# Recurrent attention block on eight cores: the prologue reordered, with queries ahead of keys and keys spread over all partitions

## The chip, the cores and the metric

One Trainium2 chip, eight cores. Each core computes one of the eight sequences of the batch and shares nothing with the others except the memory they read from and write to. The time is that of the slowest core, in microseconds (us). A core has a matrix engine (TensorE, PE in the rows; its weight loads are PEld), a vector engine (VectorE, DVE), a scalar engine (ScalarE, ACT), GpSimd (POOL), and SyncE (SP), which here issues every DMA.

## The reference

For each sequence of 1024 tokens and width 512, with 32 query heads on 8 key/value heads of width 16:

```python
xn = _layernorm(x, axis=-1)
q = (xn @ wq).reshape(b, s, 32, 16).transpose(0, 2, 1, 3)
k = (xn @ wk).reshape(b, s, 8, 16).transpose(0, 2, 1, 3)
v = (xn @ wv).reshape(b, s, 8, 16).transpose(0, 2, 1, 3)
q = _apply_rope(q, cos, sin)
k = _apply_rope(k, cos, sin)
...
scores = jnp.einsum('bhqd,bhkd->bhqk', q, k) / HEAD_DIM ** 0.5
scores = jnp.where(causal[None, None], scores, -jnp.inf)
out = jnp.einsum('bhqk,bhkd->bhqd', jax.nn.softmax(scores, axis=-1), v)
s = out.transpose(0, 2, 1, 3).reshape(b, s, DIM) @ wo
g = _silu(jnp.einsum('bsi,oi->bso', xn, weight * scale_weight[:, None]) + bias)
x = x + s * g
```

## The kernel before, in words

Tokens are worked on in two halves of 512. A half is four tiles `("T", t)` of 128 tokens: VectorE takes the statistics (`("LN", t)`) and normalizes (`("NORM", t)`, GpSimd raises to the power -0.5 in between), TensorE transposes, and ScalarE or, for tiles 2 and 3 (`DVE_T`), VectorE copies the result from PSUM into `xn_T`. TensorE then projects. A projection is a job of four chunks `("C", job, c)`, each over 128 of the 512 input features. `("K", hf)` is the keys, `("E", hf, i)` and `("O", hf, i)` the even and odd rotary components of half of the query heads, `("V", hf)` the values, `("F", t)` the gate, `("W..", t)` the output. All products of the prologue are float32. A chunk is issued as four strips of 32 output rows (`strips`, line 637), which run side by side. `("WT", n)` transposes the gate's weights (line 746), after ScalarE has scaled them (`SCALE`, line 1075).

Queries and keys go a long way before scores can be taken. ScalarE copies them from PSUM (`EVAC`), an engine rotates them (`ROPE`, lines 492 to 504: tile m = 0 is the keys, 1 and 2 are the two halves of the query heads), and ScalarE and VectorE or GpSimd split each float32 value into three bfloat16 parts (`PART`, line 1071, and `SPLIT`, line 512). SyncE stores each part to DRAM (`("STORE", m, part)`, line 531) and loads it back in another layout into `k_stack` (`KLOAD`, line 541) and `q_stack` (`QLOAD`, line 560), one group of four query heads at a time. A load waits until the stores that it reads have landed. SyncE works through one list in order, so a load that waits also holds back every store behind it.

Key tile 0 holds 64 rows (8 heads of 8 components) by 512 tokens for even and odd apart, so the vector operations on it use 64 of 128 partitions.

For each group s of four heads (s = 0 to 15) TensorE first finds the row maxima (`("A", s, i)`, lines 716 and 721), which VectorE reduces (line 824), splits (`m_parts`, lines 942 to 949) and hands back through `("M", s)` and an `MLOAD`. Then 96 slots z follow, each with four score products (`("ST", z, h)`, `st` in the rows), ScalarE's exponentials (line 1119) and the weighted sums (`("PV", z)`, `o_ps`). The remaining projections and the maxima of later groups are spread over the slots by a table. The prologue ends where the first `ST` begins. `("A", 0, 0)` is the first product that needs keys and queries from DRAM. From there on the prologue has chunks of `F` woven with `A` of groups 0 and 1.

The order of TensorE's work is the list `ORDER = PROLOGUE + slots + TAIL`. The other engines' orders are written out by hand for the prologue. `place_weights` (ScalarE, lines 1023 and 1030) rearranges the columns of `wk` and `wq` into `w_qk`.

## Time and profile before

| | |
|---|---|
| time, median of 3 runs (lowest, highest) | 353.2 us (350.98, 353.5) |
| the profiled execution's own time, and its span (slowest core) | 352.83 us, 351.1 us |
| spans of the eight cores | 345.8 to 351.1 us |
| busy: PE, PEld, DVE, ACT, POOL | 91%, 49%, 78%, 60%, 37% |
| DMA: bytes, read from and written to HBM | 24.02 MB, 16.90 MB, 6.03 MB |
| the chain that ended last: PE, DVE, DMA, issue | 56%, 29%, 7%, 4% |

The span is from the first to the last instruction of a core. The profiled execution took 1.7 us more than its span. PE is busy for nearly the whole of the slots, less so in the prologue: the page's row of forty slices (8.8 us each) begins with 5, 6, 9, 9, 9, 5, 9 and 8 tenths for PE.

### The profile page before, as it was taken

How to read it: one execution, taken by the hardware profiler on the slowest of the kernel's cores; microseconds unless marked ns; L12 is line 12 of the kernel's file. 1: busy time of each engine (PE TensorE's matmuls, PEld its weight loads, DVE VectorE, ACT ScalarE, POOL GpSimd, SP SyncE). 2: the span in 40 equal slices, each digit the busy share in tenths (PEclk: the TensorE clock that was granted, in tenths of full speed). 3: DMA queues.
4: the chain of work that ended last, by engine and by line, in shares of the span. 5: the costliest groups of instructions: out<-in, count | busy, mean ns of one | idle time of the engine just before them, and what ended most of it. 6: DMA issues, size and time to landing. Idle time of an engine off the chain costs nothing.

```text
span 351.1 us, 13836 instructions; the slowest of 8 cores (345.8 to 351.1 us)
## 1 busy us (share of the span) xinstructions
PE 318.9 (91%) x6078; PEld 171.2 (49%) x6078; DVE 275.2 (78%) x513; ACT 210.8 (60%) x452; POOL 128.6 (37%) x142
## 2 busy tenths in 40 slices
PE   5699959898888988999899999999999999999994
PEld 4332625455555566445453565556545454544440
DVE  2658837885899999999899897887999999950126
ACT  1545321274475745656479476476777869698950
POOL 2304666440798768622120221320302020203342
PEclk9998978999999999999999999999999999999998
DMA  6996764364013305231030020120000000000003
GB/s 190 283 251 120 187 138 111 116 152 120 3 48 66 78 6 176 59 119 25 3 95 3 5 78 2 39 74 3 34 4 4 2 4 4 3 3 2 2 6 119
DMA packets 15922, 24.02 MB, mean 68 GB/s; under 512 B 3774, under 2 KB 10038, under 8 KB 15670
## 3 DMA queue, kind: packets, MB, share of 16 engines
q1 hardware_dynamic: 15862, 23.14, 24.8%
q8 instruction: 48, 0.79, 0.9%
q14 instruction: 12, 0.10, 0.1%
HBM read 16.90 MB, written 6.03 MB: 65 GB/s over the span
## 4 chain that ended last, share of the span: by engine, by line
PE 56%; DVE 29%; DMA 7%; issue 4%; ACT 2%; SPq 1%; DVEq 0%
PE pp L637 23%; DVE mp L824 18%; PE st L637 12%; PE o_ps L792 11%; PE pp L716 5%; DVE m_parts L947 3%; DMA k_parts<-parts 2%; DMA x_t<-x 2%; DMA q_parts<-parts 2%; PE pp L739 1%; DVE m_parts L942 1%; DVE xn L878 1%; ACT probs L1119 1%; PE pp L721 1%; DVE m_rest L944 1%
## 5 line engine op out<-in xcount | busy, mean ns | idle before, releaser
L1119 ACT ACTIVATE probs<-st 128x512 f32<-128x512 f32 (+3 forms) x384 | 169.1, 495 | 83.1 <-PE st L637 81.2
L824 DVE TENSOR_REDUCE mp<-pp 128x1 f32<-128x512 f32 (+3 forms) x297 | 182.6, 651 | 24.1 <-PE pp L721 15.1
L637 PE MATMUL st<-q_stack,k_stack 99*32 99x512 bf16 (+3 forms) x1536 | 131.6, 327 | 1.5 <-ACT probs L1119 1.4
L1188 POOL TENSOR_SCALAR_AFFINE_SELECT probs<-probs 128x512 f32<-128x512 f32 x64 | 40.6, 635 | 112.8 <-ACT probs L1119 112.7
L792 PE MATMUL o_ps<-probs,v_ones 128*32 128x512 f32 (+3 forms) x704 | 74.5, 483 | 1.6 <-issue 1.6
L637 PEld LDWEIGHTS st<-q_stack,k_stack 99*32 99x32 bf16 x1536 | 53.9, 96 | 42.4 <-ACT probs L1119 25.6
L716 PE MATMUL pp<-k_stack,q_stack 96*32 96x352 bf16 (+10 forms) x916 | 65.6, 276 | 5.0 <-DVE mp L824 4.7
L637 PE MATMUL pp<-k_stack,q_stack 96*32 96x512 bf16 x512 | 52.0, 381 | 1.3 <-DVE mp L824 1.0
L721 PE MATMUL pp<-k_stack,q_stack 128*32 128x128 bf16 (+1 forms) x976 | 49.9, 200 | 0.0
L716 PEld LDWEIGHTS pp<-k_stack,q_stack 96*32 96x32 bf16 x916 | 31.6, 96 | 32.6 <-DVE mp L824 15.9
L637 PE MATMUL pp<-xn_T,w_qk 128*32 128x512 f32 (+1 forms) x352 | 43.2, 596 | 1.4 <-DVE mp L824 0.8
L721 PEld LDWEIGHTS pp<-k_stack,q_stack 128*32 128x32 bf16 x976 | 31.4, 97 | 18.4 <-issue 14.7
L637 PE MATMUL pp<-w_f,xn_T 128*32 128x512 f32 x256 | 35.2, 622 | 0.4 <-DVE mp L824 0.4
L637 PE MATMUL pp<-w_o,a_T 128*32 128x512 f32 x256 | 33.5, 593 | 0.2
L462 POOL TENSOR_TENSOR a_pair<-xn,r_sum 128x256 f32<-128x256 f32 x15 | 9.3, 621 | 52.5 <-DVE r_sum L885 52.5
L792 PEld LDWEIGHTS o_ps<-probs,v_ones 128*32 128x32 f32 x704 | 24.0, 110 | 7.4 <-issue 2.3
L637 PEld LDWEIGHTS pp<-k_stack,q_stack 96*32 96x32 bf16 x512 | 15.9, 95 | 19.2 <-DVE mp L824 9.3
L637 PEld LDWEIGHTS pp<-xn_T,w_qk 128*32 128x32 f32 x352 | 11.7, 115 | 14.9 <-issue 11.4
L1071 ACT CAST parts<-ev 128x1024 bf16<-128x1024 f32 (+1 forms) x12 | 12.5, 1041 | 8.7 <-POOL ev L504 5.4
L924 DVE SCALAR_TENSOR_TENSOR y_f<-pp,gate 128x512 f32<-128x512 f32 x3 | 2.1, 693 | 17.6 <-PE pp L637 17.6
L878 DVE STREAM_TRANSPOSE xn<-o_sb 128x512 f32<-128x512 f32 (+1 forms) x17 | 11.4, 668 | 4.7 <-ACT o_sb L1093 4.7
L1132 POOL TENSOR_TENSOR rstd<-mean_var,minus_half 128x1 f32<-128x1 f32 x8 | 5.4, 678 | 24.1 <-DVE mean_var L853 24.1
(79 smaller groups left out, 288.9 us busy)
## 6 DMA issues: line engine op xcount, KB each, us to landing
q_stack<-q_parts SPq DMA_DIRECT2D x16, 192.0 KB, 3.4
q_parts<-parts SPq DMA_DIRECT2D x3, 768.0 KB, 5.0
x_t<-x SPq DMA_DIRECT2D x8, 256.0 KB, 9.6
q_stack<-q_parts SPq DMA_DIRECT2D x16, 128.0 KB, 3.4
out<-x_t SPq DMA_DIRECT2D x8, 256.0 KB, 2.1
probs<-L_attn_wq SPq DMA_DIRECT2D x1, 1024.0 KB, 11.8
cos_sin<-rope_q SPq DMA_DIRECT2D x2, 512.0 KB, 9.0
probs<-L_ffn_weight SPq DMA_DIRECT2D x1, 1024.0 KB, 13.5
```

The lines of the kernel that those rows point to most:

```text
L462: queue.tensor_tensor(blocks(a_pair[:, pair % 2, :], cols)[:, :, side * HD:(side + 1) * HD], blocks(o_t[:, n % 2, :], cols)[:, :, 0:HD], r ...
L637: mm = nc.tensor.matmul(to[j:j + 32, :], stationary[:, j:j + 32], moving, start=start, stop=stop)
L716: nc.tensor.matmul(to[j:j + STRIP, 0:own], q_stack[0:DATA_ROWS, n % QBUF, one], k_stack[0:DATA_ROWS, first // HALF, g, 0:own], start=True, ...
L721: mm = nc.tensor.matmul(to[j:j + STRIP, own:width], q_stack[:, n % QBUF, one], k_stack[:, first // HALF, g, None, own:own + STRIP].to_broa ...
L792: mm = nc.tensor.matmul(o_ps[32 * h:32 * h + 32, first:first + n], v_ones[:, kt, s % KV, :], probs[:, z % PBUF, h, 0:n], start=(kt == 0), ...
L824: nc.vector.tensor_reduce(mp[:, n % 2, h:h + heads, column], got[:, 0:heads * width].rearrange("p (h k) -> p h k", h=heads), AX.X, ALU.max ...
L878: nc.vector.transpose(o_t[:, n % 2, cols], o_sb[:, n % 2, cols]).then_inc(o_turned, 1)
L947: nc.vector.tensor_copy(m_parts[:, 1, :, :], m_rest[:, :, :]).then_inc(m_step, 1)
L1071: nc.scalar.copy(parts[rows, n % 2, part, :, :], ev[rows, n % 2, :, :]).then_inc(part_copied[n], 1)
L1119: nc.scalar.activation(probs[:, z % PBUF, h, 0:n], st[:, unit % ST_BANKS, 0:n], ACT.Exp).then_inc(exp_done, 1)
L1132: nc.gpsimd.tensor_tensor(rstd[:, t:t + 1], mean_var[:, t, 1:2], minus_half[:, :], ALU.pow).then_inc(rstd_done, 1)
L1188: nc.gpsimd.affine_select(out=probs[:, z % PBUF, :, 0:P], in_=probs[:, z % PBUF, :, 0:P], pattern=[[0, R], [1, P]], compare_op=ALU.is_ge, ...
```

## The change

The diff touches the prologue, and the shape of the key tiles in both halves.

- Input features are taken from the 512 in strides of four instead of in blocks of 128 (`"(p c) n"` for the weights). The rows of `wk` and `wv` in DRAM are then 2 KB a partition instead of four of 512 B. The transposes of `xn` and of the gate's weights read every fourth column.
- Loads: `wv` goes ahead of x tiles 2 and 3, `wq` is loaded in two halves of 256 columns, and `wk` follows the first of them.
- TensorE: values of tiles 0 and 1 between the transposes, then E and O of the first query heads, then the keys, then E and O of the other heads. The prologue's jobs except K (`WHOLE_TILE`) are issued as one product of 128 output rows instead of four strips.
- Keys: PSUM and all later tiles hold the first 256 tokens in partitions 0 to 63 and the last 256 in 64 to 127, so `ROPE`, `PART` and `SPLIT` of keys have 128 rows and half the columns. Storing a part takes two DMAs with rows of 512 B instead of one with rows of 1 KB. This holds for the second half's keys too.
- `KFIRST` loads two of the eight key heads ahead, `KLOAD` the other six later. Groups 0 and 1 wait for `KFIRST` alone.
- VectorE normalizes tile 1 before it asks for tile 2, takes the statistics of tiles 4 to 7 ahead of the rotations, and does all four splits. GpSimd's splits of query tile 2 go between the gates.

```diff
+W_ORDER = (0, 1, 4, 2, 3)
...
-_k = [("C", ("K", 0), c) for c in range(2 * NC)]
-PROLOGUE = ([("T", 0), ("T", 1)] + _k[:K_A] + [("T", 2)] + _k[K_A:K_B] + [("T", 3)] + _k[K_B:]
-            + projection([("E", 0, 0), ("O", 0, 0), ("E", 0, 1), ("O", 0, 1)])
-            + [("WT", 0), ("WT", 1)] + projection([("V", 0)]) + [("WT", 2), ("WT", 3)] + projection([("F", 0)])
+_v = projection([("V", 0)])
+PROLOGUE = ([("T", 0), ("T", 1), ("T", 2), _v[0], ("T", 3), _v[1]]
+            + projection([("E", 0, 0), ("O", 0, 0), ("K", 0), ("E", 0, 1), ("O", 0, 1)]) + _v[2:]
+            + [("WT", t) for t in range(HT)] + projection([("F", 0)])
...
+WHOLE_TILE = [("E", 0, 0), ("O", 0, 0), ("E", 0, 1), ("O", 0, 1), ("V", 0), ("F", 0)]
...
-        def tile_rows(m):
-            return slice(0, KROWS if m % 3 == 0 else P)
+        def tile_columns(m):
+            return slice(0, KCOLS if m % 3 == 0 else HALF)
...
+                    for half in range(2 if i == 0 else 1):
+                        rows = slice(half * KROWS, (half + 1) * KROWS) if i == 0 else slice(0, P)
+                        cols = slice(half * KCOLS, (half + 1) * KCOLS) if i == 0 else slice(0, HALF)
+                        sp.dma_start(dst[c, :, :, cols].rearrange("c e p t -> p (c e) t"),
+                                     parts[rows, n % 2, c, :, tile_columns(n)].rearrange("p c e t -> p (c e) t")).then_inc(
+                                         stored[n][c.start], 16)
...
+                elif kind in ("KLOAD", "KFIRST"):
+                    src = k_parts[n].rearrange("c e (i h) t -> c (e i) h t", i=8)
                     first_row = (0, 3 * HD, 5 * HD)
+                    heads = slice(0, FIRST_HEADS) if kind == "KFIRST" else slice(0 if n else FIRST_HEADS, KV)
...
+                            sp.wait_ge(done, 32)
                         rows = slice(first_row[c], first_row[c] + HD * (3 - c))
-                        sp.dma_start(k_stack[rows, n].rearrange("r h t -> r (h t)"),
-                                     src[0:3 - c].rearrange("c r t -> r c t")).then_inc(k_loaded[n], 16)
+                        sp.dma_start(k_stack[rows, n, heads].rearrange("r h t -> r (h t)"),
+                                     src[0:3 - c, :, heads].rearrange("c r h t -> r c (h t)")).then_inc(
+                                         k_first if kind == "KFIRST" else k_loaded[n], 16)
...
             for t in range(2):
-                sp.dma_start(x_t[:, t, :], x[t * P:(t + 1) * P, :]).then_inc(x_loaded[t], 16)
-            sp.dma_start(raw_k, wk.rearrange("(c p) n -> p c n", p=P)).then_inc(wk_loaded, 16)
+                load_x(t)
+            sp.dma_start(w_v[:, :, :], wv.rearrange("(p c) n -> p c n", c=NC)).then_inc(wv_loaded, 16)
             for t in range(2, HT):
-                sp.dma_start(x_t[:, t, :], x[t * P:(t + 1) * P, :]).then_inc(x_loaded[t], 16)
-            sp.dma_start(raw_q, wq.rearrange("(c p) n -> p c n", p=P)).then_inc(wq_loaded, 16)
-            sp.dma_start(cos_sin[0:KROWS, 1, :, :], rope_k[0]).then_inc(table_loaded[1], 16)
-            sp.dma_start(cos_sin[:, 0, :, :], rope_q[0]).then_inc(table_loaded[0], 16)
-            for t in range(HT, NT):
-                sp.dma_start(x_t[:, t, :], x[t * P:(t + 1) * P, :]).then_inc(x_loaded[t], 16)
+                load_x(t)
+            for hh in range(2):
+                cols = slice(hh * 2 * P, (hh + 1) * 2 * P)
+                sp.dma_start(raw_q[:, :, cols], wq.rearrange("(p c) n -> p c n", c=NC)[:, :, cols]).then_inc(
+                    wq_loaded[hh], 16)
+                if hh == 0:
+                    sp.dma_start(raw_k, wk.rearrange("(p c) n -> p c n", c=NC)).then_inc(wk_loaded, 16)
+                    for t in range(HT, NT):
+                        load_x(t)
+            sp.dma_start(cos_sin[:, :, :], rope_q[0]).then_inc(table_loaded[0], 16)
+            sp.dma_start(cos_sin_k[:, :, :], rope_k[0]).then_inc(table_loaded[1], 16)
             with nc.allow_non_contiguous_dma(reason="512 scales, once"):
                 sp.dma_start(scale_c[:, :], wscale.rearrange("(c p) -> p c", p=P)).then_inc(wf_loaded, 16)
             sp.dma_start(raw_f, wf.rearrange("(c p) n -> p c n", p=P)).then_inc(wf_loaded, 16)
-            sp.dma_start(w_v[:, :, :], wv.rearrange("(c p) n -> p c n", p=P)).then_inc(wv_loaded, 16)
             sp.dma_start(bias_bc[:, :], wbias.rearrange("(a n) -> a n", a=1).to_broadcast([P, D])).then_inc(
                 bias_loaded, 16)
...
-            for name in ([("KEDGE", 0), ("QEDGE", 0), ("STORE", 0, 0), ("STORE", 0, 1), ("KLOAD", 0, (2, 1)), ("STORE", 0, 2), ("STORE", 1, 0),
-                          ("KLOAD", 0, (0,)), ("STORE", 1, 1), ("QLOAD", 0, (0,)), ("STORE", 1, 2), ("QLOAD", 0, (1, 2)),
-                          ("KEDGE", 1), ("QEDGE", 1)]
+            for name in ([("KEDGE", 0), ("QEDGE", 0), ("STORE", 1, 0), ("STORE", 0, 0), ("STORE", 1, 1), ("KFIRST", 0, (2,)),
+                          ("QLOAD", 0, (0,)), ("STORE", 0, 1), ("STORE", 1, 2), ("STORE", 0, 2), ("KFIRST", 0, (1,)),
+                          ("QLOAD", 0, (1, 2)), ("KFIRST", 0, (0,)), ("KEDGE", 1), ("QEDGE", 1), ("KLOAD", 0)]
...
+            def whole(to, stationary, moving, start, stop):
+                return nc.tensor.matmul(to, stationary, moving, start=start, stop=stop)
...
+                elif kind == "K":
                     if start:
-                        pe.wait_ge(w_placed, 2 if kind == "K" else 3 + tile)
-                    mm = strips(pp[:, bank, tokens], w_qk[:, c % NC, tile, :], xn_T[:, c % NC, tokens], start, stop)
+                        pe.wait_ge(w_placed, W_ORDER.index(4) + 1)
+                    e = c // 2
+                    for i in range(c % 2 * 2, c % 2 * 2 + 2):
+                        for half in range(2):
+                            for j in range(0, KROWS, STRIP):
+                                mm = nc.tensor.matmul(
+                                    pp[half * KROWS + j:half * KROWS + j + STRIP, bank, e * KCOLS:(e + 1) * KCOLS],
+                                    w_qk[:, i, 4, e * KROWS + j:e * KROWS + j + STRIP],
+                                    xn_T[:, i, half * KCOLS:(half + 1) * KCOLS], start=i == 0, stop=i == NC - 1)
...
+                        pe.wait_ge(k_first, 48)
+                        if n >= FIRST_HEADS:
+                            for i in range(hf + 1):
+                                pe.wait_ge(k_loaded[i], 48)
...
-                        mm = nc.tensor.transpose(pp[:, bank, c * P:(c + 1) * P], xn[:, n % 2, c * P:(c + 1) * P],
-                                                 ident[:, :])
+                        mm = nc.tensor.transpose(pp[:, bank, c * P:(c + 1) * P], xn[:, n % 2, c::NC], ident[:, :])
...
+                        mm = nc.tensor.transpose(pp[:, bank, c * P:(c + 1) * P], raw_f[:, c, n::NC], ident[:, :])
...
-            side(("LN", 0))
-            for t in range(1, HT):
-                side(("LN", t, 0))
-                side(("NORM", t - 1))
-                side(("LN", t, 1))
-            side(("NORM", HT - 1))
+            for t in range(0, HT, 2):
+                side(("LN", t))
+                side(("LN", t + 1, 0))
+                side(("NORM", t))
+                side(("LN", t + 1, 1))
+                side(("NORM", t + 1))
             run([("T", 2), ("T", 3)], [])
-            for name in ([("ROPE", 0, i) for i in range(3)] + [("LN", 4), ("SPLIT", 0, 0)]
-                         + [("ROPE", 1, i) for i in range(3)]
-                         + [("LN", 5), ("SPLIT", 1, 0), ("LN", 6), ("SPLIT", 1, 1)]):
+            for t in range(HT, NT):
+                side(("LN", t))
+            for i in range(3):
+                side(("ROPE", 1, i))
+            dve.wait_ge(roped[1], 5)
+            for name in ([("ROPE", 0, i) for i in range(3)] + [("SPLIT", 1, 0), ("SPLIT", 0, 0), ("SPLIT", 1, 1), ("SPLIT", 0, 1)]):
                 side(name)
-            run([("WT", 0), ("WT", 1)], [])
-            side(("LN", 7))
-            run([("WT", 2), ("WT", 3)], [])
+            run([("WT", t) for t in range(HT)], [])
...
-            place_weights(4)
             side(("T", 0))
             side(("T", 1))
-            for tile in range(4):
+            for tile in W_ORDER:
                 place_weights(tile)
-            for name in [("EVAC", ("K", 0)), ("EVAC", ("E", 0, 0)), ("PART", 0, 0), ("EVAC", ("O", 0, 0)), ("PART", 0, 1),
-                         ("SCALE", 0), ("SCALE", 1), ("EVAC", ("E", 0, 1)), ("SCALE", 2), ("PART", 1, 0), ("SCALE", 3),
-                         ("PART", 1, 1), ("EVAC", ("O", 0, 1)), ("EVAC", ("V", 0)), ("PART", 2, 0), ("TANH", 0),
-                         ("PART", 2, 1), ("TANH", 1), ("TANH", 2)]:
+            for name in [("EVAC", ("E", 0, 0)), ("EVAC", ("O", 0, 0)), ("EVAC", ("K", 0)), ("PART", 1, 0),
+                         ("SCALE", 0), ("PART", 0, 0), ("SCALE", 1), ("PART", 1, 1), ("PART", 0, 1), ("SCALE", 2),
+                         ("SCALE", 3), ("EVAC", ("E", 0, 1)), ("EVAC", ("O", 0, 1)), ("EVAC", ("V", 0)), ("TANH", 0), ("PART", 2, 0),
+                         ("TANH", 1), ("PART", 2, 1), ("TANH", 2)]:
...
-            power(4)
-            side(("SPLIT", 0, 1))
-            power(5)
+            for t in range(HT, NT):
+                power(t)
             for i in range(3):
                 side(("ROPE", 2, i))
-            for t in (6, 7):
-                power(t)
-            for part in range(2):
-                side(("SPLIT", 2, part))
             for t in range(HT - 1):
                 side(("G", t))
+                if t < 2:
+                    side(("SPLIT", 2, t))
```

TensorE, from the start of the program, before (`xn` in a row is a transpose, `w_qk` a chunk of K, E or O, `w_v` one of V, `w_f` one of F):

```order
L739 MATMUL pp<-ident,xn 128x128 x8
L637 MATMUL pp<-xn_T,w_qk 32x256 x4
L739 MATMUL pp<-ident,xn 128x128 x4
L637 MATMUL pp<-xn_T,w_qk 32x256 x4
L739 MATMUL pp<-ident,xn 128x128 x4
L637 MATMUL pp<-xn_T,w_qk 32x256 x24
L637 MATMUL pp<-xn_T,w_qk 32x512 x64
L746 MATMUL pp<-ident,probs 128x128 x8
L637 MATMUL pp<-w_v,xn_T 32x128 x64
L746 MATMUL pp<-ident,probs 128x128 x8
L637 MATMUL pp<-w_f,xn_T 32x512 x16
```

and after the change:

```order
L784 MATMUL pp<-ident,xn 128x128 x12
L667 MATMUL pp<-w_v,xn_T 128x128 x4
L784 MATMUL pp<-ident,xn 128x128 x4
L667 MATMUL pp<-w_v,xn_T 128x128 x4
L667 MATMUL pp<-xn_T,w_qk 128x512 x8
L707 MATMUL pp<-xn_T,w_qk 32x256 x32
L667 MATMUL pp<-xn_T,w_qk 128x512 x8
L667 MATMUL pp<-w_v,xn_T 128x128 x8
L790 MATMUL pp<-ident,probs 128x128 x16
L667 MATMUL pp<-w_f,xn_T 128x512 x4
```

The values' first half now lies between the transposes, the two 512-column query jobs lie ahead of the keys (the row of 32x256), and each query chunk is one row of 128x512 where it was four of 32x512.

SyncE, from the first store of keys or queries on, before (`split1`, `part_copied1` stand for parts of query tile 1, `stored0_2` for the landing of part 2 of key tile 0):

```order
L531 DMA k_parts<-parts 64x2x512 [waits part_copied0] x2
L541 DMA k_stack<-k_parts 16x4096 [waits stored0_0]
L541 DMA k_stack<-k_parts 32x1x4096 [waits stored0_1,stored0_0]
L531 DMA k_parts<-parts 64x2x512 [waits split0]
L531 DMA q_parts<-parts 128x2x512 [waits part_copied1]
L541 DMA k_stack<-k_parts 48x1x4096 [waits stored0_2,stored0_1,stored0_0]
L531 DMA q_parts<-parts 128x2x512 [waits part_copied1]
L560 DMA q_stack<-q_parts 48x1x2048 [waits stored1_0]
L531 DMA q_parts<-parts 128x2x512 [waits split1]
L560 DMA q_stack<-q_parts 32x1x2048 [waits stored1_1]
L560 DMA q_stack<-q_parts 16x2048 [waits stored1_2]
```

and after the change, from the second store of queries on (a store of queries and the two DMAs of the keys' first part stand ahead of these):

```order
L544 DMA q_parts<-parts 128x2x512 [waits part_copied1]
L557 DMA k_stack<-k_parts 16x1024 [waits stored0_0]
L577 DMA q_stack<-q_parts 48x1x2048 [waits stored1_0]
L544 DMA k_parts<-parts 64x2x256 [waits part_copied0]
L544 DMA k_parts<-parts 64x2x256
L544 DMA q_parts<-parts 128x2x512 [waits split1]
L544 DMA k_parts<-parts 64x2x256 [waits split0]
L544 DMA k_parts<-parts 64x2x256
L557 DMA k_stack<-k_parts 32x1x1024 [waits stored0_1,stored0_0]
L577 DMA q_stack<-q_parts 32x1x2048 [waits stored1_1]
L577 DMA q_stack<-q_parts 16x2048 [waits stored1_2]
L557 DMA k_stack<-k_parts 48x1x1024 [waits stored0_2,stored0_1,stored0_0]
```

The last stores of queries and keys now stand behind one wait for `stored0_0` and one for `stored1_0`, and no longer behind a wait for `stored0_2`. Four stores of keys have become two DMAs each, and the last load ahead of the first maxima is one of keys.

VectorE, the normalizations of tiles 0 and 1 (line 848 is the statistics, 860 the normalization), before:

```order
L848 BN_STATS stats<-x_t 128x6
L860 TENSOR_SCALAR xn<-x_t,mean_var,rstd 128x512
L851 BN_AGGR mean_var<-stats 128x2
L853 TENSOR_SCALAR mean_var<-mean_var 128x1
L848 BN_STATS stats<-x_t 128x6
L860 TENSOR_SCALAR xn<-x_t,mean_var,rstd 128x512
```

and after:

```order
L891 BN_STATS stats<-x_t 128x6
L903 TENSOR_SCALAR xn<-x_t,mean_var,rstd 128x512
L894 BN_AGGR mean_var<-stats 128x2
L896 TENSOR_SCALAR mean_var<-mean_var 128x1
L903 TENSOR_SCALAR xn<-x_t,mean_var,rstd 128x512
L891 BN_STATS stats<-x_t 128x6
```

The normalization of tile 1 no longer stands behind the statistics of tile 2.

## Rows read from the trace of the kernel before

**Rows 1.** Spans and mean granted TensorE clock of three cores.

```profile
core 4: 351.1 us, clock 0.978
core 5: 346.1 us, clock 0.975
core 6: 345.8 us, clock 0.979
```

**Rows 2.** The chain of waits, 42 to 72 us, core 4: start, us, what.

```profile
40.34 6.18 DMA q_parts<-parts
...
46.54 2.86 DMA q_stack<-q_parts
```

**Rows 3.** TensorE in order of time, core 4: start, us, what [idle before].

```profile
17.23 18.89 PE L637 MATMUL pp<-xn_T,w_qk 128*32 128x256 f32 x176
36.19 1.25 PE L746 MATMUL pp<-ident,probs 128*128 128x128 f32 x8
...
49.64 0.27 PE L716 MATMUL st<-k_stack,q_stack 96*32 96x32 bf16 x3 [3.92 <-DMA q_stack<-q_parts]
...
68.14 0.38 PE L637 MATMUL st<-q_stack,k_stack 99*32 99x512 bf16 x1
```

**Rows 4.** DMA issues in order of time, core 4: start, us of issuing.

```profile
34.76 0.59 SPq L531 DMA_DIRECT2D k_parts<-parts  x1
35.44 0.55 SPq L531 DMA_DIRECT2D q_parts<-parts  x1
38.49 0.57 SPq L541 DMA_DIRECT2D k_stack<-k_parts  x1
39.10 0.58 SPq L531 DMA_DIRECT2D q_parts<-parts  x1
...
45.42 1.46 SPq L560 DMA_DIRECT2D q_stack<-q_parts  x2
```

**Rows 5.** Windows of 2 us, core 4: busy of PE, PEld, DVE, ACT, POOL, granted clock, DMA.

```profile
50.00:52.00 2.00, 2.00 (x31) 0.64 (x21) 1.29 (x2) 0.35 (x1) 0.00 (x0) 0.50 1.16 186
```

**Rows 6.** TensorE, cores 5 and 6: first maximum, and first score product.

```profile
47.52 0.27 PE L716 MATMUL st<-k_stack,q_stack 96*32 96x32 bf16 x3 [2.08 <-DMA q_stack<-q_parts]
...
65.24 0.38 PE L637 MATMUL st<-q_stack,k_stack 99*32 99x512 bf16 x1
...
48.24 0.22 PE L716 MATMUL st<-k_stack,q_stack 96*32 96x32 bf16 x3 [3.54 <-DMA q_stack<-q_parts]
...
64.73 0.38 PE L637 MATMUL st<-q_stack,k_stack 99*32 99x512 bf16 x1
```

**Rows 7.** VectorE in order of time, core 4.

```profile
10.74 0.53 DVE L860 TENSOR_SCALAR xn<-x_t,mean_var,rstd 128x512 f32<-128x512 f32 x1
...
13.70 2.00 DVE L860 TENSOR_SCALAR xn<-x_t,mean_var,rstd 128x512 f32<-128x512 f32 x1 [0.67 <-POOL rstd L1132]
...
17.34 0.69 DVE L836 COPY xn_T<-pp 128x512 f32<-128x512 f32 x1 [1.05 <-PE pp L739]
...
22.69 1.22 DVE L498 TENSOR_TENSOR ev<-ev,cos_sin 64x1024 f32<-64x1024 f32 x1
...
28.51 0.69 DVE L492 TENSOR_TENSOR turn<-ev,cos_sin 128x512 f32<-128x512 f32 x1 [0.84 <-ACT ev L1058]
...
29.84 3.04 DVE L498 TENSOR_TENSOR ev<-ev,cos_sin 128x1024 f32<-128x1024 f32 x1
```

**Rows 8.** ScalarE by line and shape, 0 to 60 us, core 4: count, busy us, mean ns, idle before.

```profile
L1030 ACT COPY w_qk<-probs 128x512 f32<-128x512 f32 x4 | 4.0, 1073 | 1.9 <-DMA probs<-L_attn_wq 1.9
L1075 ACT ACTIVATE probs<-probs,scale_c 128x512 f32<-128x512 f32 x4 | 2.8, 715 | 0.0
```

**Rows 9.** GpSimd, then VectorE, in order of time, core 4, in the slots.

```profile
93.57 2.38 POOL L498 TENSOR_TENSOR ev<-ev,cos_sin 64x1024 f32<-64x1024 f32 x1
...
97.89 1.85 DVE L942 TENSOR_SCALAR m_parts<-mp 128x16 bf16<-128x16 f32 x1
...
100.94 1.52 DVE L947 CAST m_parts<-m_rest 128x16 bf16<-128x16 f32 x1
```

104 lines of the change are left out of this document (54 added, 50 removed).

## The prediction, made before the changed kernel was run

> **What bounds the kernel now.** I read the spans of the cores first. Core 4 is the slowest at 351.1 us, cores 5 and 6 take 346.1 and 345.8 [rows 1]. All do the same work, so some 5 us of the slowest core's time are not in the work itself. The chain of waits through the prologue says where: TensorE stands still until the first query group has come back from DRAM. A store of query parts is issued at 40.34 and has landed 6.18 us later, the load behind it takes 2.86, and the first maximum starts at 49.64 [rows 2, 3]. TensorE had been idle for 3.92 us by then [rows 3], so its own work ended at 45.7. In the DMA issues the reader sees a queue that works in order: the store at 39.10 stands directly behind a load of keys at 38.49, which waited for a store of 34.76. That is 3.7 us for a landing, and a store of queries stood behind it [rows 4].
>
> The idle time has a second price. At 50 us the granted clock is 0.50, the lower of its two levels (1.2 GHz) [rows 5]. From first maximum to first score product core 4 takes 18.5 us [rows 3]. Core 5, idle for 2.08, takes 17.7. Core 6, idle for 3.54, takes 16.5 [rows 6]. Behind the first score product the three take nearly the same: 283.0, 280.9 and 281.1 (span less that start). So what the change does to the start of the maxima, and to the idle time ahead of it, should reach the end almost whole.
>
> **The change, part by part, on core 4.**
>
> *Normalization and E, O ahead of K.* Today tile 1's normalization waits for tile 2's statistics and comes at 10.74 [rows 7]. The queue now has one such instruction less behind tile 2's arrival, some 0.5 us by the same row. The load ahead of x tiles 2 and 3 keeps its size but has 2 KB rows; I give that 0.5 (0 to 1, the rows have no price for it). Tile 3's normalization keeps its 2.00 us (0.53 for the first such row) [rows 7]: GpSimd's fill of `v_ones` still follows its power of tile 3. Its copy, at 17.34 before, then ends at 17.0 instead of 18.0. From 17.23 TensorE needs 18.89 us for 22 groups of four strips [rows 3], of which six are of 256 columns: 19 full chunks, 0.99 us each. E and O of the first heads, eight chunks, end at 24.9 (17.0 + 8 x 0.99), and with ScalarE's copy VectorE starts to rotate them at 25.5, at 28.51 today [rows 7].
>
> *Rotation.* One multiplication over 1024 columns takes 3.04 us at 29.84 and 1.22 at 22.69 with half the rows [rows 7]. The time follows columns, not rows. The long one lies beside a GpSimd split of keys, which moves to VectorE, so 1.8 us are saved. With its other four operations (0.69 each [rows 7]) query tile 1 is rotated by 29.6, and its first part is stored at 30.7 instead of 35.44 [rows 4]. Keys (K ends at 28.9, 12 chunks from the start, and is copied by 29.5) are rotated by 31.7 in half the columns, and their first part is stored at 32.2. From there three more copies and four splits alternate; the last part is ready near 36, well before today's last store of queries at 40.34 [rows 2].
>
> *The SyncE list.* Now the wait decides. The two stores of keys' part 0 are out at 33.4. With 3.7 us for a landing [rows 4] the list goes on at 37.1: load of keys, load of queries, two stores, the store of queries' last part, two stores. At 0.6 each [rows 4] this puts that store at 39.5 and keys' last at 40.7. Landing took 6.18 [rows 2], with a load of all eight key heads just ahead, now of two; 3.7 is the other end, and I take the middle, 4.9: 44.4. Then comes the load of queries and, last, of keys, 45.0 plus 2.9 [rows 2]. **The maxima start at 47.9 instead of 49.64: 1.7 us** (0.5 to 3.5). The second DMA for each key part costs 0.6 of issue three times, counted above. On that the Trainium skill speaks against the change ("DMA: Bandwidth & Descriptors", Rules for kernel authors): two transfers to disjoint partition halves share the same engines and should be one. By that rule the split brings nothing back on the DMA side; with one DMA for each part the store would lie at 38.3 and the start 1.2 us sooner.
>
> *TensorE as cover.* 20 chunks from 17.0 end at 36.9. The values left are eight products; 16 transposes at 1.25/8 us [rows 3] take 2.5; values 2.3 by twice a weight load of 0.145 each (estimated from the same row); F(0) 3.7, as four chunks at 0.93. TensorE is done at 45.4 and idles 2.5 us. That is like core 5 (2.08), so from maxima to scores I take its 17.7 instead of 18.5: **0.8 us** (0 to 2.0, core 6) [rows 3, 6].
>
> *Keys of the second half.* On GpSimd 64x1024 took 2.38 [rows 9]; 128x512 should take half. Seven such operations, 11.8 us, become 5.9. Beside them VectorE's sixteen-column operations last 1.85 and 1.52, though each is tiny. **I take 1.0 us** (0 to 3.0, both removed).
>
> *Transposes reading every fourth column.* No row has this on TensorE. The nearest: ScalarE's rearranging copy of 512 elements takes 1.073, its contiguous one 0.715 [rows 8], half as much again. On transposes of 0.156 [rows 3] that is 0.3 us a tile. T(3) lies on the path, and T(4) to T(7) lie in the first slots, where TensorE is the bound: 1.5 at most, nothing at least. **I take -0.6.** The Trainium skill ("SBUF — State Buffer", Door 1: The DMA port swizzle) has lines of 16 bytes and a penalty for each access that crosses to a new one, which a stride of four float32 does each time. By that rule the cost is sure, by the row on ScalarE it is likely; I keep the middle.
>
> *At nothing:* whole products instead of strips. Today's transposes load 128 columns and multiply in 0.156 us each, and the product of a full chunk lasts far longer, so the loads lie beneath it. GpSimd's later splits of query tile 2: their store stands behind group 0's `MLOAD`, near 63 us. The six key heads loaded later are needed by group 2 in the slots.
>
> **Sum.** 1.7 + 0.8 + 1.0 - 0.6 = 2.9. The profiled execution's own time is 352.8 (351.1 of span), 0.4 under the median of the runs, 353.2. **352.8 - 2.9 = 349.9 us.**
>
> **Rivals.**
>
> *A, the clock stays up.* If keys land as early as their bound the idle time shrinks below 2 us and no core falls to the lower level. Core 6 did without it even at 3.54, so it is partly luck of when. Then 16.5 instead of 17.7 from maxima to scores on all cores, and a start at 46.9: 2.2 more, 347.7 us.
>
> *B, the list eats the gain.* If the first loads still fill the DMA engines when the keys' first part is stored, it lands at 38.5 or later, and every later store moves with it. The maxima start at 49.6. Only the slots' part remains, 1.0 - 0.6: 352.4 us. For it: loads are as many bytes, and one wait holds three stores that were ready. Against: today's DMA is quiet at the time of the store of 34.76, which landed in 3.7 [rows 4].
>
> *C, slower: the weight loads of whole products show.* A float32 chunk has two weight loads. If each of 0.145 us stands alone instead of beneath the product, the 16 chunks of E and O and the four of F(0) take 5.8 us more, E and O of the first heads end 2.3 later, and TensorE is done at 51.2, after which the maxima start, 1.6 later than today. With the slots' part halved and half of the clock's gain lost, 352.8 + 1.6 - 0.5 + 0.6 = 354.5 us. It decides from 2.5 us of exposed loads on, 0.06 a load. Against it: 0.156 a transpose leaves no room for load and product in turn at the lower speed of a float32 product.
>
> **How the numbers follow.** The forecast 0.42, A 0.26, B 0.22, C 0.10. One per cent, about what a measurement of this kernel can tell from no change, is 3.5 us: below 349.7 or above 356.7. A is faster, and under half of the forecast's own spread (347.3 to 352.0); B is within 1%, and so is C unless it is as bad again. That gives 0.45, 0.50 and 0.05. The range for eight in ten goes from 346.3, beyond A, to 353.3, leaving out C and the lowest start.
>
> **What would show it.** In the profile after: T(1) transposed near 8 us; queries' first part stored ahead of keys' near 31; the last store of queries at 39.5; the first maximum at 47.9 after 2 to 3 us of idle; first score product near 65.5; transposes of T(4) to T(7) at 0.65 us a tile or at 0.95; a chunk of E at 0.86 to 1.06 us as a whole product. It is wrong if TensorE, and not a DMA, ends the wait for the first maximum, or if the gain up to the first score product is not seen again at the end.

## The result, and the profile after

The changed kernel takes 349.74 us (median of 20 runs, 347.92 to 353.85), the kernel before 352.88 (20 runs beside them, 349.75 to 355.56). The ratio is 0.9919, 95% interval 0.9898 to 0.9939: 0.8% faster, and 349.9 was forecast. The ratio leaves out slow runs, which lie over 1.5% above the fastest of their kernel (two of the changed kernel's). The sum came out through errors of both signs, though, and one of its steps failed. The first rows of after are the spans of its slowest core and of two others.

```profile
core 1: 347.5 us, clock 0.978
core 2: 341.2 us, clock 0.984
...
core 6: 346.7 us, clock 0.979
```

All cores do the same work, so the middle of the eight is steadier than the slowest. Each column below is the median over the eight cores of one profiled execution; the prediction's own numbers were for core 4.

| | before | after | forecast |
|---|---|---|---|
| TensorE done ahead of the first maximum | 45.0 | 42.9 | 45.4 |
| first maximum starts | 49.2 | 45.6 | 47.9 |
| from there to the first score product | 17.7 | 20.0 | 17.7 |
| from there to the end of the span | 281.5 | 278.4 | 0.4 less |

So 3.6 us were gained up to the first maximum, 2.3 given back up to the first score product, and 3.1 gained in the slots. The slowest core, which sets the time, gained less than the middle: its span went from 351.1 [rows 1] to 347.5, and the mean over the cores from 348.6 to 343.9.

TensorE of the slowest core of after, core 1, in order of time (start, us, what, idle before):

```profile
15.72 7.37 PE L667 MATMUL pp<-xn_T,w_qk 128*128 128x512 f32 x16
23.02 4.41 PE L707 MATMUL pp<-xn_T,w_qk 128*32 128x256 f32 x64
27.36 7.64 PE L667 MATMUL pp<-xn_T,w_qk 128*128 128x512 f32 x16
34.84 1.95 PE L667 MATMUL pp<-w_v,xn_T 128*128 128x128 f32 x16
...
39.11 3.60 PE L667 MATMUL pp<-w_f,xn_T 128*128 128x512 f32 x8
...
47.07 0.27 PE L761 MATMUL st<-k_stack,q_stack 96*32 96x32 bf16 x3 [4.37 <-DMA k_stack<-k_parts]
...
62.69 0.28 PE L777 MATMUL pp<-ident,m_parts 128*32 128x128 bf16 x2 [2.73 <-DVE m_parts L992]
...
69.10 0.40 PE L662 MATMUL st<-q_stack,k_stack 99*32 99x512 bf16 x3
```

These answer to [rows 3]. TensorE is done at 42.7 and then waits for keys, no longer for queries; this core waits 4.37 us, the others 0 to 4.2. A second wait of 2.73 us is new in its size (1.4 on core 4 before; in after 1.6 to 2.9 on six of the other cores): it ends with VectorE's `m_parts`, the split maxima of group 0. The DMA issues of the same core, which answer to [rows 4]:

```profile
29.05 0.39 SPq L544 DMA_DIRECT2D q_parts<-parts  x1
31.29 1.32 SPq L544 DMA_DIRECT2D k_parts<-parts  x2
32.85 0.39 SPq L544 DMA_DIRECT2D q_parts<-parts  x1
36.81 0.34 SPq L557 DMA_DIRECT2D k_stack<-k_parts  x1
37.19 0.60 SPq L577 DMA_DIRECT2D q_stack<-q_parts  x1
...
39.12 0.58 SPq L544 DMA_DIRECT2D q_parts<-parts  x1
...
41.71 1.18 SPq L577 DMA_DIRECT2D q_stack<-q_parts  x2
43.00 0.54 SPq L557 DMA_DIRECT2D k_stack<-k_parts  x1
```

The list stands still from 33.2 to 36.8 for the landing of keys' part 0; behind it wait three parts that are ready. The chain of waits of core 1 has that landing, the last load, and then two VectorE instructions of sixteen columns:

```profile
31.99 4.80 DMA k_parts<-parts
...
43.00 4.03 DMA k_stack<-k_parts
...
58.87 1.19 DVE m_parts L985
60.09 2.05 DVE m_rest L987
```

Beside those two, GpSimd in order of time (the addition of a gate, then `SPLIT` of query tile 2):

```profile
58.75 1.27 POOL L1191 TENSOR_TENSOR gate<-gate,y_f 128x512 f32<-128x512 f32 x1
59.98 2.12 POOL L519 TENSOR_TENSOR parts<-ev,parts 128x1024 bf16<-128x1024 f32 x1
```

Each small instruction ends with the GpSimd operation it started beside: 60.06 against 60.02, and 62.13 against 62.10. Where nothing is beside them they take 0.17 us. And the wait has a price of its own. Windows of core 1 (busy time of PE, PEld, DVE, ACT and POOL, granted clock, DMA share, GB/s):

```profile
47.00:50.00 3.00, 2.93 (x49) 1.42 (x53) 1.31 (x3) 0.93 (x2) 0.21 (x1) 0.50 1.18 187
...
60.00:63.00 3.00, 0.31 (x9) 0.22 (x13) 2.44 (x4) 0.00 (x0) 2.10 (x2) 0.89 0.00 0
63.00:66.00 3.00, 3.00 (x48) 1.27 (x52) 1.72 (x4) 0.63 (x1) 1.29 (x2) 0.54 0.02 4
```

The clock is at its lower level twice: behind the wait for keys, as before [rows 5], and again from about 62 us, behind the wait for the split maxima. Cores 4, 5 and 7, which had waited at most 1.1 us for keys, have the second stretch alone, and core 2 has neither.

Core 6 is the exception. Its four small instructions take 0.17 to 0.18 us each and TensorE does not wait for them, but it had stood still ahead of a chunk of `F`, for a reason that the profile does not show:

```profile
55.37 1.01 PE L662 MATMUL pp<-w_f,xn_T 128*32 128x512 f32 x1 [2.97 <-issue]
```

That core still took 19.8 us from first maximum to first score product, and 280.9 behind it, with a wait of 2.5 us for a DMA of `m_rows` that no other core has in that size. Cores 0, 2 and 3 have such standstills of 1.4, 0.5 and 0.6 us, so the small instructions don't account for all of the 2.3 us; what causes the standstills stays open.

In the slots most of the gain lies at one place. Up to 20 us behind the first score product the kernels run alike, but for single waits on single cores (0.5 to 1.6 us on four cores before, 0.2 to 2.5 on three after). Before, TensorE of every core then waits (core 4):

```profile
91.23 0.23 PE L732 MATMUL pp<-ident,m_parts 128*32 128x128 bf16 x2 [1.21 <-DVE m_parts L949]
...
103.11 0.28 PE L716 MATMUL pp<-k_stack,q_stack 96*32 96x128 bf16 x4 [0.69 <-DVE mp L824]
103.79 1.06 PE L637 MATMUL pp<-xn_T,w_qk 128*32 128x512 f32 x8 [0.26 <-DVE mp L824]
```

After, these waits, 2.2 us in all, are gone on every core; the next ones (0.92 + 0.51 + 0.28 some 41 us behind the first score product) are in both. Followed from exponential to exponential, in the middle of the cores, the changed kernel is 2.7 us ahead from some 40 us behind the first score product on, and gains another 0.35 near 190 us. VectorE beside the first of them, before and after (core 4; core 1):

```profile
88.86 1.00 DVE L947 CAST m_parts<-m_rest 128x16 bf16<-128x16 f32 x1
```

```profile
88.07 0.32 DVE L990 CAST m_parts<-m_rest 128x16 bf16<-128x16 f32 x1
```

The instruction is the same, but GpSimd's rotation of keys beside it takes 0.73 us instead of 1.28.

### The profile page after: what moved, and what is told of

It is laid out like the page before. It is cut to its first block, busy times and chain, and to the rows that moved or that the text cites. A ratio compares the mean times of both kernels' runs of the same rounds, so it can differ in the third digit from the quotient of the medians.

```text
span 347.5 us, 13486 instructions; the slowest of 8 cores (341.0 to 347.5 us)
## 1 busy us (share of the span) xinstructions
PE 319.7 (92%) x5894; PEld 177.2 (51%) x5894; DVE 270.7 (78%) x514; ACT 207.7 (60%) x449; POOL 119.5 (34%) x141
## 4 chain that ended last, share of the span: by engine, by line
PE 59%; DVE 28%; DMA 4%; issue 3%; SPq 2%; ACT 2%; POOL 0%; DVEq 0%; ACTq 0%
PE pp L662 20%; DVE mp L867 16%; PE st L662 13%; PE o_ps L835 11%; PE pp L761 5%; PE pp L667 2%; PE pp L707 2%; DVE m_parts L990 2%; DMA x_t<-x 2%; DVE m_rest L987 1%; DMA k_parts<-parts 1%; DVE xn L921 1%; ACT probs L1161 1%; DMA k_stack<-k_parts 1%; PE pp L766 1%
## 5 line engine op out<-in xcount | busy, mean ns | idle before, releaser
L761 PE MATMUL pp<-k_stack,q_stack 96*32 96x352 bf16 (+9 forms) x916 | 66.0, 277 | 4.2 <-DVE mp L867 4.0
L662 PE MATMUL pp<-w_f,xn_T 128*32 128x512 f32 x224 | 33.4, 645 | 0.4 <-DVE mp L867 0.4
L1128 ACT ACTIVATE gate<-y_f 128x512 f32<-128x512 f32 x8 | 5.0, 629 | 23.3 <-DVE y_f L950 23.3
L662 PE MATMUL pp<-xn_T,w_qk 128*32 128x512 f32 x128 | 17.8, 593 | 0.5 <-DVE mp L867 0.5
L667 PE MATMUL pp<-xn_T,w_qk 128*128 128x512 f32 x32 | 15.0, 624 | 0.1
L1199 POOL TENSOR_TENSOR x_t<-x_t,gate 128x512 f32<-128x512 f32 x6 | 7.6, 1279 | 12.3 <-DVE gate L967 12.3
## 6 DMA issues: line engine op xcount, KB each, us to landing
probs<-L_ffn_weight SPq DMA_DIRECT2D x1, 1024.0 KB, 18.3
```

The lines of the kernel that those rows point to most:

```text
L662: mm = nc.tensor.matmul(to[j:j + 32, :], stationary[:, j:j + 32], moving, start=start, stop=stop)
L667: return nc.tensor.matmul(to, stationary, moving, start=start, stop=stop)
L761: nc.tensor.matmul(to[j:j + STRIP, 0:own], q_stack[0:DATA_ROWS, n % QBUF, one], k_stack[0:DATA_ROWS, first // HALF, g, 0:own], start=True, ...
L1199: nc.gpsimd.tensor_tensor(x_t[:, n, :], x_t[:, n, :], part, ALU.add).then_inc(added, 1)
```

## Experiments

Theory: the gain is paid back where GpSimd's operations hold up VectorE's smallest ones, and the same mechanism, the other way round, gave the gain in the slots. Rivals: the clock after the first wait; GpSimd's sum instead of the length of one operation; other parts of the change.

In all of these runs the kernel before took 359.8 to 360.6 us, not 353: many cores were granted 0.81 of the clock for some 160 us, until about 182 us after their start in every profile that shows it. So only ratios, and rows at the same granted clock, are compared. Where spans are averaged over all cores, the runs are those with every core's mean clock near 0.9. The first four experiments ran beside each other on one chip, the next four on the same chip later, the last four on another.

**Splits ahead of the gates.**

```diff
-            for t in range(HT - 1):
-                side(("G", t))
-                if t < 2:
-                    side(("SPLIT", 2, t))
+            for part in range(2):
+                side(("SPLIT", 2, part))
+            for t in range(HT - 1):
+                side(("G", t))
```

> The changed kernel with one part undone: GpSimd does both splits of query tile 2 ahead of the gates, and ScalarE's second copy of that tile goes back ahead of the second tanh. Theory (the split of query tile 2 now lies beside group 0's four 16-column vector operations, lines 985 to 992, and TensorE waits for them): these four take about 2.2 us from first to last instead of 3.7, TensorE's wait ahead of M(0) falls from 2.7 to 1.4 us, the second stretch at half clock (3.4 us on four of eight cores) is gone, and from first maximum to first score product it takes 18 us instead of 20. Time: 1.5 to 2.5 us under the changed kernel, ratio to the kernel before 0.985 to 0.988. Rival (the stretch grew for another cause, the bank order or the clock): the wait stays above 2 us or the stretch stays near 20 us; ratio 0.992.

ScalarE's second copy of the tile moves with them. Ratio 0.9902 (0.9879 to 0.9925), short of the 0.985 to 0.988 expected. TensorE's wait for the split maxima fell to 0 to 0.5 us, and no core has a stretch at 0.50 behind it. From first maximum to first score product it took 18.0 to 19.6 us, at a granted clock of 0.81; the run of the stores below, which leaves GpSimd's order alone, took 19.9 to 21.4 there at the same clock. The mechanism is shown.

**The same, and gate 1 waits for group 0's first small operation.**

```diff
+                if t == 1:
+                    pool.wait_ge(m_step, SPLITS[0])
                 side(("G", t))
```

> The same as the last, and further: both of ScalarE's copies of query tile 2 go ahead of the first tanh, and GpSimd's gate of tile 1 waits until group 0's maxima are split. Nothing of GpSimd is then beside the four 16-column operations. Theory: they take 0.9 us in all, TensorE waits less than 1 us ahead of M(0), no second stretch at half clock; 1.2 us below the last run, ratio 0.981 to 0.985. Rival: the gate that was put off is needed by the sum y_f of tile 3 and stalls VectorE there; then no better than the last run.

Both of ScalarE's copies of query tile 2 lie ahead of the first tanh. Ratio 0.9889 (0.9865 to 0.9914), short of the 0.981 to 0.985 expected, and not to be told from the last run's. VectorE's four small operations on core 3:

```profile
55.93 0.18 DVE L985 TENSOR_SCALAR m_parts<-mp 128x16 bf16<-128x16 f32 x1
56.14 0.18 DVE L987 SCALAR_TENSOR_TENSOR m_rest<-mp,m_parts 128x16 f32<-128x16 f32 x1
56.35 0.18 DVE L990 CAST m_parts<-m_rest 128x16 bf16<-128x16 f32 x1
56.56 0.18 DVE L992 TENSOR_TENSOR m_parts<-m_rest,m_parts 128x16 bf16<-128x16 f32 x1
```

0.8 us from first to last on every core, up to 3.8 in the changed kernel, and TensorE does not wait. Six cores took 17.0 to 17.5 us from first maximum to first score product.

Averaged over all cores, the span is 352.3 us here, 353.1 in the last run, 354.7 in the run of the stores and 356.7 in the kernel before (each within 0.4). One part of the gain is paid back later: behind the first score product it is 289.2 us here and 288.5 in the run of the stores. The two go alike to 0.1 us until some 115 us behind it, and the 0.6 us arise where the granted clock rises from 0.81 to full. That rise comes near 182 us whatever the kernel has done by then, so a core that began its slots sooner has more of them at the lower clock.

**All stores ahead of the loads.**

```diff
-            for name in ([("KEDGE", 0), ("QEDGE", 0), ("STORE", 1, 0), ("STORE", 0, 0), ("STORE", 1, 1), ("KFIRST", 0, (2,)),
-                          ("QLOAD", 0, (0,)), ("STORE", 0, 1), ("STORE", 1, 2), ("STORE", 0, 2), ("KFIRST", 0, (1,)),
+            for name in ([("KEDGE", 0), ("QEDGE", 0), ("STORE", 1, 0), ("STORE", 0, 0), ("STORE", 1, 1), ("STORE", 0, 1),
+                          ("STORE", 1, 2), ("STORE", 0, 2), ("KFIRST", 0, (2,)), ("QLOAD", 0, (0,)), ("KFIRST", 0, (1,)),
```

> The changed kernel with all six stores of keys and of query tile 1 ahead of every load on SyncE's list. Theory (three stores that are ready by 35 us stand behind the wait for keys' first part, which costs 2 to 3 us): the last store goes out near 36 us instead of 40, and the first maximum starts 1.5 to 2.5 us sooner than in the changed kernel (median of the cores 45.6). As TensorE's own work ends at 42.5, the gain ends at about 43.5. Time 1 to 2 us under the changed kernel. Rival (the DMA engines are the limit, not the list): the stores land as late, and the first maximum stays within 0.5 us of 45.6; ratio 0.992.

Ratio 0.9899 (0.988 to 0.9918). First maxima at 44.1 to 46.0, TensorE idle for 0 on seven cores and 1.7 on one. What follows took 19.9 to 21.4 us, with 2.4 of waiting for the split maxima on seven cores: the start is better, the place that gives it back is untouched.

**GpSimd's fill of `v_ones` ahead of its powers.**

```diff
+            nc.gpsimd.memset(v_ones..., 1.0).then_inc(consts, 1)
             for t in range(HT):
                 power(t)
...
-            nc.gpsimd.memset(v_ones..., 1.0).then_inc(consts, 1)
```

> The changed kernel with GpSimd's fill of v_ones ahead of its first power instead of behind its fourth. Theory (the fill holds up VectorE's normalization of tile 3, 2.00 us instead of 0.55): that row falls to 0.55, tile 3 is transposed 1.4 us sooner, E and O start up to 1.4 us sooner, limited by ScalarE's placing of wq near 13.5 us, and the first maximum comes 0.7 to 1.4 us sooner. Time about 0.7 us under the changed kernel, ratio 0.990. Rival: DMA landings set the first maximum whatever the start; ratio 0.992.

Ratio 0.997 (0.9942 to 0.9998), where 0.990 was expected and the run of the stores beside it has 0.9899. The changed kernel itself did not run beside it, so how much the edit loses is not shown; the gain that was expected did not come. Tile 3's normalization takes 0.55 instead of 2.00, but TensorE transposes tile 3 hardly earlier: at 13.0 in the middle of the cores, against 13.3 in the run of the stores (core 0):

```profile
11.33 1.91 PE L667 MATMUL pp<-w_v,xn_T 128*128 128x128 f32 x8
13.03 1.04 PE L784 MATMUL pp<-ident,xn 128*128 128x128 f32 x4
```

It is busy with the values of tile 0 until then. E starts at 15.1 in the middle of the cores, against 15.7, and TensorE's work ahead of the first maximum ends at 44.3, against 44.8: of the 1.4 us forecast 0.5 arrive, as the long normalization was mostly hidden. Two cores have a stretch at 0.50 behind each of the two waits, and from first maximum to first score product it took 20.6 to 23.7; why this edit should bring that about stays open.

**The changed kernel itself, and three edits of it.** Of these four no ratio is given, as most runs had some cores at 0.9. Compared are the spans of cores whose mean clock was above 0.965, over all runs.

> The changed kernel itself, beside the four single edits of it, on the chip of these runs. On the chip of the result it took 0.992 of the kernel before; every theory expects 0.992 within 0.003 again, gates of the first tiles multiplied ahead of GpSimd's splits, 2.2 to 3.8 us from the first to the last of VectorE's sixteen-column operations ahead of group 0's split maxima, and TensorE idle for 1.6 to 2.9 us behind them on most cores.

The changed kernel: mean 344.8 us over 40 cores, the kernel before 347.7 over 44, 0.992 again. Here 278.3 to 279.3 us lie behind the first score product.

**The clock kept up** by 70 extra products.

```diff
-                for _ in range(WARM if op == ("T", 0) else 0):
+                for _ in range(WARM if op == ("T", 0) else 70 if op == ("A", 0, 0) else 0):
```

> Extra work, used by nothing: 70 products of 128 columns in bfloat16 on TensorE right ahead of the wait for the first maximum (30 of them take 3.38 us at the lower level ahead of the first transpose, so 70 take some 4 us at the higher). Theory: the idle time ahead of the first maximum costs twice, by itself and by the granted clock of 0.50 that follows it. Then the maxima start no earlier (47 us on a core that waited 4.4 us, up to 1.5 later on one that waited less than 2), the granted clock stays up from there to the first score product, that stretch takes 2 to 3 us less on cores that were idle for over 3, and the whole comes to 1 to 2 us less than the changed kernel. Rival: the clock falls in a later idle time anyway (the 2.2 to 2.9 us ahead of the split maxima), so the time stays within 0.3 us or grows by up to 1.5.

Mean 344.6 over 48 cores: no difference. Windows of core 1:

```profile
46.00:50.00 4.00, 2.04 (x56) 1.23 (x60) 1.54 (x3) 0.21 (x1) 0.00 (x0) 1.00 1.01 211
...
58.00:62.00 4.00, 1.17 (x34) 0.79 (x38) 3.50 (x5) 0.00 (x0) 2.65 (x2) 0.71 0.04 13
62.00:66.00 4.00, 4.00 (x36) 1.47 (x32) 1.32 (x3) 0.63 (x1) 2.54 (x2) 0.50 0.18 51
```

Here the clock stays up behind the first wait and falls behind the second, which is 3.28 us on every core; seven of the eight cores have a stretch at 0.50 there, and core 2 has one at 49.0 as well. The rival is right: whoever wants the clock must remove both waits. The one core without a fall took 18.1 us from first maximum to first score product, the others 19.2 to 21.2.

**Strips instead of whole products.**

```diff
-WHOLE_TILE = [("E", 0, 0), ("O", 0, 0), ("E", 0, 1), ("O", 0, 1), ("V", 0), ("F", 0)]
+WHOLE_TILE = []
```

> The whole products of E, O, V and F(0) turned back into four strips of 32 columns each. Prediction's step: whole products cost and give nothing, so the first maximum starts within 0.5 us of the changed kernel's and the whole time within 0.7. Rival: whole products are what ended TensorE's prologue at 42.7 us instead of the 45.4 forecast, as the stretch at a granted clock of 0.81 is 8.7 to 9.1 us on some cores with them and 14.3 to 15.1 on all cores before; then TensorE's last product ahead of the first maximum ends 1 to 2.5 us later, the idle time behind it shrinks by as much, and the first maximum of cores that hardly waited starts 1 to 2 us later, 0.5 to 1 us in the whole time.

Mean 345.9 over 28 cores, 1.1 more, give or take 1.1. On the four cores at full clock in both profiles TensorE is done at 40.7 to 42.1 with strips, 40.3 to 41.6 without, half a microsecond. That lies beneath a wait in both. Whole products may bring a little; it can't be told from nothing here.

**GpSimd's work on the later keys doubled in count.**

```diff
+                if m == 3:
+                    queue.tensor_tensor(spare[:, 0, :], ev[:, b, 0, cols], table[:, 1, :], ALU.mult)
+                    queue.tensor_tensor(spare[:, 1, :], ev[:, b, 1, cols], table[:, 0, :], ALU.mult)
...
```

> Extra work: each of GpSimd's seven operations on the keys of the second half (five of the rotation, two splits) has a twin of the same size ahead of it that writes to a spare tile, so that GpSimd spends on these keys what it spent before the change (11.8 us) and not 6.6; the layout over 128 partitions and all else stay. Theory: the 3.1 us gained between the first score product and the end came from GpSimd and VectorE taking turns less; then 2 to 3 us of them are lost again, and TensorE's idle time within 40 us behind the first score product is back at 3 to 4 us from 0.3. Rival: they came from something else (projections ahead of their time, or the weights' layout), and the time stays within 0.7 us of the changed kernel's.

Mean 344.2 over 34 cores, and 278.6 us (median of eight cores, two at 279.9 and 280.4) behind the first score product; without it 278.7. The theory as I had put it there, that GpSimd's sum counts, fell. Two rows of core 4, VectorE's and GpSimd's, show why:

```profile
82.08 0.32 DVE L1001 CAST m_parts<-m_rest 128x16 bf16<-128x16 f32 x1
```

```profile
81.63 0.73 POOL L501 TENSOR_TENSOR spare<-ev,cos_sin_k 128x256 f32<-128x256 f32 x1
82.32 0.72 POOL L502 TENSOR_TENSOR spare<-ev,cos_sin_k 128x256 f32<-128x256 f32 x1
```

The small operation ends (82.40) with the short one beside it (82.36) and goes through between two of them.

**The same work, longer operations.**

```diff
+                    queue.tensor_tensor(fold(turn[:, mine, 0, :]), fold(ev[:, b, 0, :]), twice(1),
+                                        ALU.mult).then_inc(roped[m], 1)
...
-            cols, b = tile_columns(m), m % 2
+            cols, b = (slice(0, HALF) if m == 3 else tile_columns(m)), m % 2
```

> Extra work: each of GpSimd's seven operations on the keys of the second half runs over twice the columns in one instruction (the upper half of each tile holds numbers that nothing uses, the table is read twice), so that each lasts as long as before the change: 1.28 us where it took 0.73, 2.1 to 2.4 where it took 1.2. This gives GpSimd the same total as twins of the same size gave it, which hardly moved the span behind the first score product (278.6 in the middle of the cores against 278.7). Theory now: it is the length of a single GpSimd operation that counts, since a sixteen-column operation of VectorE that starts beside one ends only with it. Then TensorE's idle times of the kernel before come back, 1.2 us ahead of group 1's split maxima and 0.7 + 0.3 some 12 us later, and the span behind the first score product is 280.5 to 281.5 on cores whose clock is up; the time is 2 us over the changed kernel's. Rival: the gain there came from something else; it stays at 278 to 279.3.

Ratio 0.9979 (0.9947 to 1.0011), no gain left that can be told. TensorE, VectorE and GpSimd of core 2:

```profile
91.49 0.23 PE L801 MATMUL pp<-ident,m_parts 128*32 128x128 bf16 x2 [0.48 <-DVE m_parts L1016]
```

```profile
89.48 0.63 DVE L1014 CAST m_parts<-m_rest 128x16 bf16<-128x16 f32 x1
...
90.63 0.71 DVE L1016 TENSOR_TENSOR m_parts<-m_rest,m_parts 128x16 bf16<-128x16 f32 x1
```

```profile
88.81 1.28 POOL L502 TENSOR_TENSOR turn<-ev,cos_sin_k 128x512 f32<-128x512 f32 x1
90.04 1.27 POOL L504 TENSOR_TENSOR turn<-ev,cos_sin_k 128x512 f32<-128x512 f32 x1
```

VectorE's hold-ups are back, both ending with a GpSimd operation, and the wait ahead of group 1's split maxima with them, on all eight cores. GpSimd's seven operations sum to 11.7 us, less than the 13 of the fourteen short ones, which brought no wait. TensorE's wait is 0.48 us and not 1.2, and the pair 12 us later is absent, presumably as TensorE's own work lasts longer at 0.81 of the clock and covers more. Followed through the slots, the run is level with the run of the stores until 18 us behind the first score product, and 0.6 us behind it from 25 to 115 us; the rise of the clock then hides half of that (288.8 us against 288.5 in all). So the hold-ups and the wait are shown to come from the length of one operation. Their full size at full clock was not shown (2 us were expected), and the slots explain only a small part of this ratio; the changed kernel did not run beside it, so the rest stays open.

**GpSimd's long operations in halves**, for query tiles 2, 4 and 5. The multiplication over 1024 columns in `ROPE` is halved in the same way as `SPLIT`, which is shown.

```diff
-            queue.tensor_tensor(left, ev[:, b, :, cols], parts[:, b, part, :, cols],
-                                ALU.subtract).then_inc(split[m], 1)
+            for e in range(2 if m in (2, 4, 5) else 1):
+                both = slice(e, e + 1) if m in (2, 4, 5) else slice(0, 2)
+                made = queue.tensor_tensor(left[:, both], ev[:, b, both, cols], parts[:, b, part, both, cols],
+                                           ALU.subtract)
+            made.then_inc(split[m], 1)
```

> GpSimd's operations over 1024 columns on query tiles 2, 4 and 5 (one of the rotation and two splits for each, 2.1 to 2.4 us) each in two of 512 columns; same work, more instructions. By the theory that a small operation of VectorE waits for the end of the one GpSimd operation beside it, the longest of VectorE's sixteen-column operations ahead of group 0's split maxima falls from 2.0 to 1.1 us, the four of them from 3.7 to 2.6, and TensorE's idle time there from 2.8 to 1.6; the 0.9 + 0.5 us some 41 us behind the first score product shrink to 0.3. The time is 1 to 2 us under the changed kernel's. Rival: what counts is GpSimd's sum; then VectorE is held up by the next piece again, and the time stays within 0.5.

Ratio 0.9927 (0.9898 to 0.9956), against 0.9979 for the long ones beside the same runs of the kernel before. The longest of the four small operations takes 1.1 us, the four together 2.75 on six cores, and TensorE waits 1.43 there. Behind the first score product it is 286.8 us against 288.5 in the run of the stores; the difference arises 43 to 80 us behind it, where tiles 4 and 5 are rotated and split (up to there the two agree to 0.02 us), and three waits of TensorE there (0.26, 0.26 and 0.52 us) are gone. Same work on GpSimd, shorter operations, less time: it is the length. Averaged over all cores the span is 352.6 us against 355.7 with the long operations (within 0.5 and 0.3) and 356.5 in the kernel before; part of that is the keys' own extra length in the run of long operations.

**Short operations, and splits ahead of the gates.** The two edits together.

> The short operations, and with them the order of the earlier run that had no split of query tile 2 beside VectorE's sixteen-column operations (both splits ahead of the gates, gate 1 only behind group 0's first small operation). Theory: the stretch from the first maximum to the first score product takes 17 to 19 us where TensorE did not wait for the maxima, against 19.9 in the changed kernel, TensorE waits 0 ahead of the split maxima, and the span behind the first score product keeps its 278 to 279.5. The time is 347.5 to 349, 1 to 2 us under the changed kernel's. Rival: what is gained ahead of the first score product is lost in the slots (281 there, as on the one core of the changed kernel whose small operations went undisturbed), and the time is the changed kernel's.

Ratio 0.9863 (0.983 to 0.9896). Both gains stand beside each other: 0.8 us for the small operations, no wait, and 287.1 behind the first score product, where the same order with long operations had 289.2. The 2 us arise at the same place, 47 to 76 us behind it, so the rival, that the slots lose what the start gains, is refuted. What is left is the wait for keys: four cores waited 2.7 to 3.9 us and had a stretch at 0.50 (18.3 to 19.8 us up to the first score product); three waited 0.6 or less and had none (17.0 to 17.1). The eighth, without either, took 18.9, with 0.8 us of standing that the profile puts down to no wait. The first maximum of core 5:

```profile
48.67 0.23 PE L767 MATMUL st<-k_stack,q_stack 96*32 96x32 bf16 x3 [3.58 <-DMA k_stack<-k_parts]
```

**And all stores first.**

> As the kernel with short operations and splits ahead of the gates, and with all six stores of the first tiles ahead of the first load on SyncE's queue. Theory: the list is no longer held up between the stores by the wait for keys' part 0, the cores' first maxima start at 44 to 46 us with no core over 47 (43.3 to 47.1 in the changed kernel), so the slowest core gains 1 us more: 347 to 348.5. Rival: TensorE has only just done its work by then (42.7 us), so an earlier landing buys at most the few cores that waited, and the time is within 0.4 us of the kernel without this.

Ratio 0.9803 (0.9779 to 0.9827), 353.4 us against 360.3: the fastest here, 2% under the kernel before. TensorE and SyncE of core 0:

```profile
41.19 4.38 PE L673 MATMUL pp<-w_f,xn_T 128*128 128x512 f32 x8
45.49 0.23 PE L767 MATMUL st<-k_stack,q_stack 96*32 96x32 bf16 x3
```

```profile
33.91 1.23 SPq L550 DMA_DIRECT2D k_parts<-parts  x2
35.19 0.59 SPq L550 DMA_DIRECT2D q_parts<-parts  x1
35.83 1.24 SPq L550 DMA_DIRECT2D k_parts<-parts  x2
37.11 0.59 SPq L563 DMA_DIRECT2D k_stack<-k_parts  x1
...
40.40 0.55 SPq L563 DMA_DIRECT2D k_stack<-k_parts  x1
```

The last store is out at 37.1 and the last load at 40.4; on the eight cores that load lies at 38.6 to 41.9, in the run before at 40.1 to 44.4. Seven cores don't wait for keys at all, and the eighth waits 0.4. Six of them take 17.0 to 17.1 us to the first score product, one 17.7, one 19.7 (it stood for 1.55 us in which the profile shows no wait). The rival, that an earlier landing buys at most 0.4, is refuted: it buys 0.6%, since it is the slowest cores, and their clock, that it helps. The mean over the cores falls from 351.1 to 349.7 us, the slowest core of a run from 353.8 to 351.3.

## Why the prediction was right in the whole, and where it failed

- **Start of the maxima, 1.7 forecast, 3.6 measured: mis-sized.** On core 1 the steps up to the list came as put or up to 1.7 sooner: query part stored at 29.05 (30.7), keys' at 31.29 (32.2), list going on at 36.81 (37.1), last query store 39.12 (39.5). That the list stands behind keys' part 0 held; the landing took 4.80 us, not 3.7. The landing of the last store of queries, put at 4.9, held up nothing: from 36.81 to 43.00 issue follows issue, and the two loads behind that store went out at 41.71 and 42.33, the second, which needs it, 3.2 us after the store. The last load took 4.03 instead of 2.9. On the other cores the first landing was shorter, and the list went on at 34.2 to 35.9.
- **TensorE done at 45.4: too late**, measured 42.5 to 44.0. E began at 15.7 instead of 17.0, since tile 3's normalization came 2.2 us sooner than before and not 1.0; values took 1.95 instead of 2.3. Whole chunks took 0.92 to 0.96 us, inside the 0.86 to 1.06 given.
- **The clock, 0.8 gained: wrong sign.** The first wait shrank as forecast, but a second one grew. The step that failed is "At nothing: GpSimd's later splits of query tile 2". I looked at who waits for their result and not at what runs beside them. Once moved behind the gates, the second split, and a gate's addition ahead of it, lie beside VectorE's split of the maxima, which TensorE waits for. From maxima to scores 2.3 us were lost, part of them to standstills that the profile doesn't explain; at a granted clock of 0.81 the experiments took 4 us out of this stretch (21.2 to 17.2 in the middle of the cores) by the order of GpSimd's and ScalarE's work, from the run of the stores to that with the gate held back.
- **Keys of the second half, 1.0 forecast with 3.0 as the bound: 3.1 in the slots**, 2.2 of them in the two waits shown. The two slow sixteen-column operations of [rows 9] were the right rows. I had halved them by the sum of GpSimd's time; what counts is the length of the one operation beside them. Of the remaining 0.9, 0.5 is gained by some 40 us behind the first score product and 0.35 near 190 us; the cause of neither was sought.
- **Strided transposes, -0.6: mis-sized, some -0.4.** The first transposes take 1.13 us at the lower level, before 1.12. Those of tiles 4 to 7 take 0.72 to 0.75 us against 0.63 to 0.66, some 0.4 us for the four. The Trainium skill ("SBUF — State Buffer", Door 1: The DMA port swizzle) has a penalty for each new 16-byte line; the trace agrees that there is one, of 0.02 us on a transpose of 0.16 at full clock.
- **The stores split in two** were not tried as one DMA each. They cost 0.6 us of issue three times, as put.
- **Rivals.** A needed the clock to stay up; in the changed kernel it did not, on the last kernel it did on all eight, worth 1.2 to 2.8 us a core by the run of short operations and splits. B did not come: it put the landing of the keys' first part at 38.5 or later, and on core 1, the latest, it came at 36.8; what it says of ready stores behind one wait was right, as the last experiment shows. C did not show: a whole chunk took 0.92 to 0.96 us.

That 349.9 met 349.7 is owed to 1.9 too little at the start and 2.7 too little in the slots, against 3.1 too much for the stretch between (0.8 gained was put, 2.3 lost was measured), and to a slowest core that gained less than the middle.

## What to carry to other kernels

Beside the few small VectorE instructions that the bounding engine waits for, look at what GpSimd runs, and how long one such operation is: cut it short or order it elsewhere, even where its total stays. Price a moved instruction by its new neighbours, not only by who reads its result. In an in-order DMA list put every store that is nearly ready ahead of the first load that waits, and look at the slowest core: waits of under 1 us on one core were 4 on another.

## What the runs showed of the hardware that was not expected

- VectorE's operation of sixteen columns, 0.17 us alone, took 0.32, 0.63, 1.18 or 2.04 us and ended each time within 0.05 us of GpSimd's operation. All 158 of them in the profile of after that took over 0.25 us did so, and all 176 before; the longest took 2.3 us, and 1.2 us with GpSimd's operations in halves. `TENSOR_REDUCE` of 512 columns, which reads PSUM here, takes 0.68 us beside a GpSimd operation and without one. The Trainium skill ("SBUF — State Buffer", Who interferes with whom) has it so: VectorE and GpSimd share a port pair as an exclusive lock for a whole instruction, which copies, casts and tensor-scalar forms can want, and reductions do not; an instruction with two inputs in SBUF contends with a GpSimd instruction that reads SBUF. The trace agrees, also for the normalization of 2.00 us beside a fill that reads nothing (0.55 where the fill was moved away).
- The granted clock of 0.81 lasted 8.7 to 15.1 us of the prologue in the profile of after, some 160 us in most experiments, and was absent on all cores of one profile (the changed kernel, 350.55 us). The Trainium skill ("TensorE: Matmul & The Clock Gate", Part 1: The HAM clock gate) names 13/16 as the level of a current limiter with three or more busy cores on a die; the level agrees, and here it came and went between runs of one kernel, and ended near 182 us of a run with the same products going on.
- With hold-ups of about the old length, TensorE's waits in the slots were smaller at 0.81 than in the kernel before at full clock (0.48 us for 1.2, nothing for 0.7 + 0.3). That a slower TensorE hides what it waits for is the likely reading; the kernel before was not profiled at 0.81.
